# A DLRM tower with CIN layers: all seven layer-0 products in three rounded passes, z kept in W0's tiles

**Trace summary.** One profiled execution on the slowest core, in us unless ns is written; L12 is line 12 of the kernel. 1 busy time (PEld: TensorE's weight loads), 2 busy tenths in 40 slices (PEclk: granted clock), 3 DMA queues, 4 the chain that ended last, 5 costly groups with the idle time before them and its releaser, 6 DMA issues.

```text
span 652.5 us, 14128 instructions
## 1 busy us (share of the span) xinstructions
PE 619.3 (95%) x2563; PEld 471.9 (72%) x2563; DVE 579.9 (89%) x1230; ACT 548.8 (84%) x1735; POOL 433.0 (66%) x409
## 2 busy tenths in 40 slices
PE   0399999999999999999999999999999999999998
PEld 0157787877787877878787878787777878776573
DVE  0468999999999999999999999999999999999780
ACT  2167989989898989898998989898989889898572
POOL 6779996969696978878686969697885537120000
DMA  7533405041323223150404141322314040000100
GB/s 226 132 98 84 123 12 140 18 129 29 106 53 82 77 54 105 19 140 6 137 17 132 28 115 45 87 71 59 99 26 131 6 134 15 12 2 17 65 0 1
DMA packets 44273, 46.15 MB, mean 71 GB/s; under 512 B 20896, under 2 KB 27264, under 8 KB 44233
## 3 DMA queue, kind: packets, MB, share of 16 engines
q1 hardware_dynamic: 38626, 43.59, 23.6%
q0 software_dynamic: 5120, 1.32, 2.5%
q10 hardware_dynamic: 487, 0.74, 0.4%
HBM read 44.30 MB, written 1.31 MB: 70 GB/s over the span
## 4 chain that ended last, share of the span: by engine, by line
PE 89%; DVE 4%; issue 2%; DMA 2%; POOL 2%; ACTq 0%; DVEq 0%; ACT 0%; SPq 0%
PE ya L509 12%; PE ya L510 12%; PE ya L511 12%; PE yd L509 9%; PE yd L511 8%; PE yd L510 8%; PE acc L485 6%; PE misc L492 5%; PE acc L481 3%; PE acc L480 3%; PE acc L482 2%; DVE chain L632 2%; POOL emb L389 1%; PE yd L583 1%; PE yd L590 1%
## 5 line engine op out<-in xcount | busy, mean ns | idle before, releaser
L758 ACT ACTIVATE prods<-ya,x0t 128x128 f32<-128x128 f32 x1472 | 451.8, 510 | 46.1 <-PE ya L511 45.3
L632 DVE SCALAR_TENSOR_TENSOR chain<-yd,x0t,chain 128x128 f32<-128x128 f32 x768 | 218.1, 342 | 1.8 <-PE yd L511 1.6
L389 POOL DMA_INDIRECT emb<-in_tables,rows x160 | 158.4, 990 | 36.3 <-issue 26.5
L303 POOL TENSOR_TENSOR prod<-tiles,x0a 120x512 f32<-120x512 f32 x105 | 136.8, 1304 | 65.2 <-DMA tiles<-x_rows 61.0
L509 PE MATMUL ya<-w1h,x1h 128*128 128x512 f32 (+1 forms) x384 | 172.4, 449 | 1.1 <-DVE x1l L698 1.1
L510 PE MATMUL ya<-w1l,x1h 128*128 128x512 f32 (+1 forms) x384 | 147.4, 384 | 0.0
L511 PE MATMUL ya<-w1h,x1l 128*128 128x512 f32 (+1 forms) x384 | 147.2, 383 | 0.0
L647 DVE TENSOR_REDUCE x2t<-prods 128x128 f32<-128x1792 f32 x64 | 129.2, 2019 | 2.4 <-DVE chain L632 0.3
L647 DVE TENSOR_REDUCE prods<-prods 128x128 f32<-128x1536 f32 x64 | 111.7, 1745 | 0.0
L509 PE MATMUL yd<-w1h,x1h 128*128 128x512 f32 x256 | 102.1, 399 | 1.9 <-DVE prods L632 1.6
L424 POOL TENSOR_TENSOR prod0l<-prod,prod0h 120x512 fp32r<-120x512 f32 x70 | 91.1, 1302 | 17.7 <-ACT prod0h L767 17.1
(11 more groups left out here) (99 smaller groups left out, 601.2 us busy)
## 6 DMA issues: line engine op xcount, KB each, us to landing
tiles<-x_rows SPq DMA_DIRECT2D x236, 78.0 KB
x0a<-x_rows SPq DMA_DIRECT2D x45, 80.0 KB
emb<-in_tables,rows POOLq DMA_INDIRECT x160
w<-in_w SPq DMA_DIRECT2D x3, 832.0 KB, 10.7
w<-in_w SPq DMA_DIRECT2D x13, 192.0 KB, 2.5
tiles<-x_rows SPq DMA_DIRECT2D x32, 42.0 KB
x<-x_rows SPq DMA_DIRECT2D x16, 78.0 KB
x<-x_rows SPq DMA_DIRECT2D x16, 77.8 KB
```

The lines of the kernel that those rows point to most:

```text
L303: engine.tensor_tensor(prod0[:, i % L0_PRODS, :], tiles[:, slot, :], x0a[:, :], ALU.mult).then_inc(prod0_ready, 1)
L389: pool.indirect_dma_start(emb[:, c % 2, fo * D:(fo + 1) * D], None, a["tables"], bass.IndirectOffsetOnAxis(ap=rows[:, c, fo:fo + 1].bitcas ...
L632: dve.scalar_tensor_tensor(out, product, x, run if step else b1[:, :], ALU.mult, ALU.add).then_inc(yd_used, 1)
L758: mm = act.activation(prods[:, :, slot_of(q) + i], ya[(NA * g + k) % YA][:, i * H:(i + 1) * H], ACT.Copy, scale=turned(c)[:, g * F1 + j:g ...
```

**Starting point.**

- measured time, median of 3: 654.66 us (653.82 to 654.77)
- profiled execution, own time: 654.33 us
- its span in the trace: 652.5 us, 14128 instructions
- TensorE matmul (PE) busy: 619.3 us, 95%
- VectorE (DVE) busy: 579.9 us, 89%
- ScalarE (ACT) busy: 548.8 us, 84%
- GpSimd (POOL) busy: 433.0 us, 66%
- chain of waits that ended last: PE 89%, DVE 4%, issue 2%, DMA 2%, POOL 2%
- granted TensorE clock: 1.00 of full

**Task.**

```python
# B = 512 samples, F0 = 39 fields, D = 16, three CIN layers of 128, all float32
e = jnp.stack([tbl_0[ids[:, 0]], ..., tbl_38[ids[:, 38]]], axis=1)      # (512, 39, 16)

def _cin_layer(X0, Xi, W, b):
    H = W.shape[0]
    Wr = W.reshape(H, F0_, Fi)
    return jnp.einsum('hjk,bjd,bkd->bhd', Wr, X0, Xi) + b[None, :, None]

Xi = X0 = e
for W, b in ((W0, b0), (W1, b1), (W2, b2)):
    Xi = _cin_layer(X0, Xi, W, b)
    res.append(Xi.sum(axis=2))
z = jnp.concatenate(res, axis=1)
h = jnp.concatenate([z, dense_ctx], axis=1)
h = jnp.maximum(h @ W_top1 + b_top1, 0.0)
h = jnp.maximum(h @ W_top2 + b_top2, 0.0)
y = h @ W_top3
```

**Patch.** All seven layer-0 products of a chunk (from chunk 2 on) go through the three passes. ScalarE rounds the sixth product after block 0 of the third group and the seventh after block 5. GpSimd subtracts the sixth remainder behind the seventh product, and the seventh remainder right after it. `w0h`, `w0l` get seven tiles in place of five. `z` is no tensor of its own any more but the first four tiles of W0's, and `sum_dims` of chunk 0 waits until chunk 1 has used those tiles.

```diff
-SPLIT, SPLIT_FROM = (0, 1, 2, 3, 4), 2
-HIGH_AFTER = {0: (3, 4), 1: (0, 0), 2: (0, 5), 3: (1, 0), 4: (1, 5)}
+SPLIT, SPLIT_FROM = tuple(range(T0)), 2
+HIGH_AFTER = {0: (3, 4), 1: (0, 0), 2: (0, 5), 3: (1, 0), 4: (1, 5), 5: (2, 0), 6: (2, 5)}
...
-        w0 = sb("w0", [K0, T0, H])
+        w0_z = sb("w0_z", [P, T0, H])
+        w0 = w0_z[0:K0, :, :]
...
-        z = sb("z", [P, B])
...
+        z_tiles = B // H
+        z = w0_z[:, 0:z_tiles, :].rearrange("p i n -> p (i n)")
...
                         multiply0(pool, c + 1, i)
                         if c + 1 >= SPLIT_FROM and i - 1 in SPLIT:
                             split_product(c + 1, i - 1)
+                        if c + 1 >= SPLIT_FROM and i == T0 - 1:
+                            split_product(c + 1, i)
...
             def sum_dims(c):
+                if isinstance(c, int) and c == 0:
+                    dve.wait_ge(l0_done, T0 + z_tiles)
                 dve.tensor_reduce(z[:, bass.ds(c * CB, CB)].rearrange("p (g b) -> p g b", g=GROUPS),
```

**Estimate beforehand.** TensorE was taken to set the pace between start and tail; 654.7 - 4.5 (28 products in three passes) + 0.7 (VectorE's little room) = 650.9 us, range 649.3 to 654.0.

**Effect.** About level: a run takes 0.26% less time than it did.

The changed kernel takes 652.82 us, the median of 11 runs (650.86 to 653.54), against 654.62 us for 11 runs of the kernel before (653.06 to 656.44). The ratio is 0.9974, with a 95% interval of 0.9965 to 0.9983: 1.8 us faster, where 3.8 us were forecast. The profiled execution took 650.86 us, the lowest of the eleven, so its span is compared with care and the chunks are compared instead.

A forecast was written before the change was run, and what follows sets the result against it.

The forecast's parts named there:

- give-back: About 0.7 us added back because VectorE, busy 38.72 of 40 us, has little room to follow a faster TensorE.
- A plain product costs 0.86 us and one in three passes 0.70 us, so 28 of them save 4.5 us: On TensorE, two products in each of 14 chunks save 0.16 us per converted tile, 4.5 us in all.
- All of that lies on the path that sets the end: TensorE, busy all 40.00 us of the stretch, sets the pace, so the whole 4.5 us shortens the kernel.
- The other reason given: VectorE's sums wait for ScalarE's multiplies; named with VectorE's little room as grounds for giving back about 0.7 us.
- ScalarE and GpSimd absorb the added work: ScalarE's 18.9 us of roundings fit in 46.1 us of waits, GpSimd's 36.5 us of subtractions in 65.2 us.
- The way to a slower end that was named: ScalarE falls behind in the third group, delaying VectorE's sums and TensorE's yd buffers: 659.6 us; slower given chance 0.11.
- The wait added ahead of the z sum costs nothing: The wait before z should be over already: its four tiles are multiplied ahead of the block VectorE reads there.
- the wider split of the weights lies beside other work: At the kernel's start, the wider weight split was said to lie beside other work; no cost entered the sum.

**Why the prediction was right in its direction and wrong in its size.**

The forecast was 650.9 us; the kernel took 652.82 us against 654.62 us, so 1.8 us of a forecast 3.8 us were gained. The time lies inside the range of 649.3 to 654.0, but the sum behind the forecast had one step wrong, and its give-back was four times too small.

**The main cause.** Of the 0.30 us that TensorE saves in a chunk with the two tiles (the layer-0 products that now go through three passes), it spends 0.20 us again in a wait for VectorE. The chain is this. A chunk is worked through in four groups, and in each group four of layer 1's blocks, called yd, are handed to VectorE through two PSUM buffers. TensorE finishes the first yd block of a chunk's fourth group. From that result on VectorE works 8.9 us without a real pause (the multiply-adds of the group's four yd blocks, the second sum of the group before, the remainder of layer 1's next input, the first sum of its own group). Only then is the buffer free for the second yd block of the next chunk. The seventh tile is multiplied right behind the block that starts this work, so TensorE's saving there only makes it arrive earlier at the buffer. With the fourth group's first sum cut to half of its columns in both kernels, 0.8 us less for VectorE, the wait went, and the change was worth its full 0.30 us in a chunk (35.04 to 34.75 us); the kernel before then took 650.40 us and the changed one 647.13.

**Step by step.**

- *A plain product costs 0.86 us and one in three passes 0.70 us, so 28 of them save 4.5 us.* Right as work. The stretch between two Gram matmuls (one stands at the same place in every group) that holds both tiles went from 9.51 to 9.22 us, and over 14 chunks it shrank by 4.4 us.
- *All of that lies on the path that sets the end.* This step failed. It rested on TensorE being busy for 40.00 us out of 40. But the records of its matmuls overlap, and a wait of 0.1 us at the second yd block of a chunk was hidden in them already before the change: two matmuls 0.33 us apart where 0.23 is the rule here. In the fourth group of a chunk VectorE set the pace, and the seventh tile lies there. The sixth tile lies ahead of it and came through: with VectorE's sum of layer 0's output over the dimension (the z sum) moved from the third group to the second, the chunk was 0.16 us shorter than before the change, one tile's worth, and the kernel took 651.17 us. With the z sum in its place 0.10 us was left. The missing 0.06 us is the z sum's: with it in the third group VectorE has no pause ahead of the fourth and starts it 0.04 us late. The same move in the kernel before changed nothing (654.10 us, and the same 35.24 us for a chunk).
- *VectorE has little room to follow, so 0.7 us is given back.* Right that VectorE cannot follow, but mis-sized: the stretch behind the tiles grew by 0.20 us a chunk, 2.9 us over 14 chunks in place of 0.7. The 0.7 was a guess about an average, 38.72 us busy in 40. The room has to be read where TensorE waits for VectorE, and there was none left: TensorE waited already. The other reason given, that VectorE's sums wait for ScalarE's multiplies, played next to no part: the changed kernel's list of waits has none of a sum for ScalarE, and without ScalarE's added roundings and GpSimd's subtractions the chunk was only 0.03 us shorter.
- *ScalarE and GpSimd absorb the added work.* Right. With the roundings and subtractions done but the two products multiplied plainly as before, the kernel took 654.68 us, the time of the kernel before (ratio 0.9999, 0.9988 to 1.0010). With the passes and without the added work it took 652.15 us, and the chunk was 0.03 us shorter than with it. The way to a slower end that was named, ScalarE's lag passing through VectorE's sums, did not happen.
- *The wait added ahead of the z sum costs nothing, and the wider split of the weights lies beside other work.* No wait of the z sum stands in the trace of the changed kernel. Neither was tried alone, but the kernel that had both and multiplied the two products plainly took the 654.68 us just named.

A wrong idea came up on the way: that VectorE limits from the third group on, because it has no pause there in the changed kernel. With the z sum taken out of that group VectorE did pause, for 0.59 us, and TensorE's wait stayed but for 0.06 us. How much an engine without a gap limits is read from who waits at the end of its run, and for how long.

What stays open is small. The medians of the changed kernel and the one before differ by 1.8 us and the 14 chunks of their traces by 1.45 us; the rest was not followed up. The start varies by more than that: the first Gram matmul stands between 51.3 and 54.1 us in the eight traces, in no order that goes with the change.

**What to carry to other kernels.**

A saving counts in the stretch where it is made, and a busy share over many microseconds does not say who limits there. Take a marker that recurs, such as the Gram matmul here, and measure the distance between markers in each stretch. Where TensorE's starts are wider apart than their usual 0.23 us, look whose buffer it waits for, even if the profile shows it busy and its idle column says nothing. If the instruction that is to be made faster lies between the start of the other engine's run and the wait at its end, price the saving at zero until that run is shortened: here leaving out half of one sum on VectorE (64 of its 128 columns, which the result needs, so it only shows what the wait costs) took the changed kernel from 652.8 to 647.1 us, three times what the change was worth by itself.

**What the runs showed of the hardware that was not expected.**

- Small waits of TensorE hardly appear in the idle time of its matmuls, since a record is 0.39 us long and the next one starts 0.23 us after it: of the 0.20 us by which one step was widened, 0.03 us lies outside the records. They can be read from the starts, and from the waits of the weight loads: 7.1 us before, 10.0 us after, 3.0 us in the changed kernel with the sum cut.
- GpSimd's two subtractions more in each chunk, 36.6 us in all (91.1 to 127.7 us), left VectorE's instructions as long as they were: the multiply-add 342 ns before and 343 after, the two sums 1745 and 2019 ns before, 1746 and 2019 after. The Trainium skill, "SBUF — State Buffer", section Who interferes with whom, says that VectorE and GpSimd share a pair of ports, that tensor_reduce on trn2 never contends for it, and that a VectorE instruction with two SBUF inputs contends with GpSimd's reads. The trace agrees for the sums, at 1745 and 1746 ns. The multiply-add here takes one of its two tiles from PSUM, so no run shows what two SBUF inputs would do.
